# A macaron block on one core: the last pair of row tiles worked tile by tile, one product placed earlier, and the last rows stored in three pieces

## Chip, core and metric

The kernel runs on one core of a Trainium2 chip. The metric is the device time of one execution in microseconds. Before the change the median of three runs is 283.27 us (283.02 to 283.32).

## What is computed

The input x is 8 sequences of 512 rows of 128 numbers. Three layers follow each other, each added to x: half a gated feed-forward layer, a causal attention, and half the same feed-forward layer again. Each begins with a normalisation of the rows. In the feed-forward layer both operands of each product are first rounded to a 4-bit grid in blocks of 16 numbers:

```python
def fp4_quant_dequant(x):                  # blocks of 16 along the last axis
    scale = max(max|block| / 6, 1e-12)
    idx = searchsorted(MID, |block / scale|)
    return GRID[idx] * sign(block) * scale
def fp4_linear(x, w): return einsum('bsk,nk->bsn', quant(x), quant(w))
gate = fp4_linear(x, w_gate); y = fp4_linear(x, w_up)     # 128 -> 352
return fp4_linear(silu(gate) * y, w_down)                 # 352 -> 128
x = x + 0.5 * ffn(norm(x)); x = x + attention(norm(x)); x = x + 0.5 * ffn(norm(x))
```

## The kernel before

All rows stay on the chip, in `resid` (128 partitions, 32 tiles of 128 columns, one tile for 128 rows; a sequence has four). The kernel is five programs, one for each engine, each with its own fixed order; semaphores alone hold them together. `run_layers` lists the order of the stages for every engine; at the end it runs `steps(last, 1, B + 1)`, the steps k = 1 to 9 of the last feed-forward layer. In that layer g = 8 + b counts the sequences, and n = 2g + j counts pairs of row tiles. So sequence 5 (b = 5) has the pairs 26 and 27, sequence 6 the pairs 28 and 29, sequence 7, the last, 30 and 31. The prediction calls pairs by these numbers.

The path of one pair is long and goes over all engines. PE makes `gate` (L1131) and `up` (L1139) into the banks `b_g` and `b_u`, 352 columns for each of the two tiles. ACT takes the silu of the gate (L634), DVE multiplies it with the up product (`hidden`, L867). DVE takes the largest number of each block (L871), a scale (`h_down`, L881) and its inverse (`h_inverse`, L889). POOL multiplies the hidden rows with the inverse (`h_quotient`, L470). ACT squares that into the bank `b_s` (`h_square`, L644), and DVE makes the rounded grid in two instructions that read the bank: `h_add_magic` (L910) and `h_take_magic` (L918). POOL multiplies the grid with the scales, one instruction for each tile (`h_rescale`, L481). PE transposes (`h_transpose`, L1152), ACT copies (`h_copy`, L652), and PE makes the down product into the bank `b_d` (`down`, L1171), one quarter of the bank for each tile of a sequence.

A step k interleaves stages of several pairs. PE's step has the gates and ups of sequence k, the transposes and down product of pair j = 1 of sequence k - 2, then those of pair j = 0 of sequence k - 1. Steps 8 and 9 have no new sequence: step 8 has the transposes and down products of the pairs 29 and 30, step 9 those of pair 31.

When the four tiles of a sequence are down, ACT copies the bank to the buffer `down_out` (`down_copy`, L663), and POOL adds it to `resid` (`add_down`, L489), which lets SP store the sequence: one transfer of 256 KB (L377). For sequence 7 DVE adds the bank to `resid` itself (`finish_last`, L925) and SP stores it. In the first feed-forward layer PE instead adds the rows by a product with the identity ahead of the down product (L1167), and ACT copies the finished sum to `resid` (`ffn_finish`, L657). POOL's order in the last steps is: rescaling of pair 27, quotient 29, rescaling 28, quotient 30, add of sequence 5 (step 7); rescaling 29, quotient 31, rescaling 30, add of sequence 6 (step 8); rescaling 31 (step 9).

Of the kernel before, what the change touches and what calls it, by code (L numbers as in the profile page):

```python
# [7 lines left out]
ALU = mybir.AluOpType  # L8
# [3 lines left out]
P = 128  # L12
# [15 lines left out]
def macaron_kernel(nc, x, W_q, W_k, W_v, w_gate, w_up, w_down, out):  # L28
# [16 lines left out]
    with ExitStack() as ctx:  # L45
# [151 lines left out]
        s_rinv = sem("rinv_ready")  # L197
        s_att = sem("attention_done")
        s_out = sem("stored")

# [161 lines left out]
        @block.sync  # L362
        def _(sp):
            sp.dma_start(resid[:, 0:T, :], x_v[:, 0:T, :]).then_inc(s_x0, 16)
            sp.wait_ge(s_wzero, 2)
            sp.dma_start(w_raw[0][0:WR, :].rearrange("p (c k) -> p c k", c=WC),
                         w_gate.rearrange("(c p) k -> p c k", p=WR)).then_inc(s_w[0], 16)
            sp.dma_start(w_raw[1][0:WR, :].rearrange("p (c k) -> p c k", c=WC),
                         w_up.rearrange("(c p) k -> p c k", p=WR)).then_inc(s_w[1], 16)
            sp.dma_start(resid[:, T:2 * T, :], x_v[:, T:2 * T, :]).then_inc(s_x1, 16)  # L370
            sp.dma_start(w_raw[2][:, :], w_down).then_inc(s_w[2], 16)
            sp.dma_start(resid[:, 2 * T:, :], x_v[:, 2 * T:, :]).then_inc(s_x2, 16)
            for n, w in enumerate((W_q, W_k, W_v)):
                sp.dma_start(qkv_raw[:, n, :], w).then_inc(s_wqkv, 16)
            with sp.Fori(0, B) as b:
                sp.wait_ge(s_ffn, b + B + 1)
                sp.dma_start(out_v[:, bass.ds(b * T, T), :], tiles(b)).then_inc(s_out, 16)  # L377
            sp.wait_ge(s_out, 16 * B)


        @block.gpsimd
        def _(pool):
# [91 lines left out]

            def h_rescale(n, j, start):
                pool.wait_ge(s_hgrid, n + 1)
                pool.wait_ge(s_hns, n + 1)
                if not start:
                    pool.wait_ge(s_hT, 2 * n - 2)
                for t in range(2):  # L480
                    g.tensor_tensor(hq[:, j, t, 0:F].rearrange("p (n k) -> p n k", k=BLOCK),  # L481
                                    h_ngrid[:, j, t * F:(t + 1) * F].rearrange("p (n k) -> p n k", k=BLOCK),
                                    h_nscale[:, j, t * FB:(t + 1) * FB].unsqueeze(2)
                                    .to_broadcast([P, FB, BLOCK]), ALU.mult).then_inc(s_hq, 1)
# [6 lines left out]
            def ffn(base):  # L491
                def step(b, k, new_rows=True, parts=(0, 1, 2)):
# [4 lines left out]
                    if 0 in parts:  # L497
                        if pair(2 * k - 3):
                            h_rescale(2 * g - 3, 1, start and k == 2)
                        if x1:  # L500
                            pool.wait_ge(s_xsum, base + x1[0])
                            x_quotient(base + x1[0], x1[1])
                        if pair(2 * k - 1):
                            h_quotient(2 * g - 1, 1)
# [7 lines left out]
                    if 2 in parts:  # L512
# [5 lines left out]
                        if pair(2 * k):  # L518
                            h_quotient(2 * g, 0)
                        if seq(k - 2) and not start and k < B + 1:  # L520
                            add_down(b - 2)
# [39 lines left out]
        def _(act):  # L561
# [74 lines left out]
            def h_square(n, j, bank):  # L636
# [5 lines left out]
                else:  # L642
                    act.wait_ge(s_hgrid, n)
                s.activation(b_s[:, :, 0:F], h_v4[:, j, :].rearrange("p (t f) -> p t f", t=2), ACT.Square,  # L644
                             scale=ROUND_SQUARE ** 0.5).then_inc(s_hsq, 1)

            def h_copy(n, start):
                for t in range(2):
# [4 lines left out]

            def ffn_finish(n, b):

                act.wait_ge(s_down, 4 * n + 4)
                s.activation(tiles(b), b_d[:, :].rearrange("p (t d) -> p t d", t=T), ACT.Copy).then_inc(s_ffn, 1)  # L657

# [6 lines left out]
            def ffn(base):  # L665
                def step(b, k, new_rows=True, parts=(0, 1, 2)):
# [16 lines left out]
                    if 1 in parts:  # L683
                        if x1 and not start:
                            x_round_number(base + x1[0], 4 + x1[0])
                        if pair(2 * k - 3):
                            h_copy(2 * g - 3, False)
                        if pair(2 * k - 1):
                            h_square(2 * g - 1, 1, "rounded")
# [7 lines left out]
                        if pair(2 * k - 3) and start:  # L697
                            ffn_finish(g - 2, b - 2)
                        elif pair(2 * k - 3) and k < B + 1:
                            down_copy(g - 2)  # L700
# [94 lines left out]
        def _(dve):  # L795
# [117 lines left out]
            def h_take_magic(n, j, start):  # L913
                dve.wait_ge(s_hsum, n + 1)
                if not start:
# [3 lines left out]
                                       ALU.add, ALU.subtract).then_inc(s_hgrid, 1)  # L919

            def finish_last():

                dve.wait_ge(s_ffn, 2 * B - 1)
                dve.wait_ge(s_down, 8 * B)
                v.tensor_tensor(tiles(B - 1), b_d[:, :].rearrange("p (t d) -> p t d", t=T), tiles(B - 1),  # L925
                                ALU.add).then_inc(s_ffn, 1)

            def ffn(base):
                def step(b, k, new_rows=True, parts=(0, 1, 2)):
# [33 lines left out]
                    if 2 in parts:  # L963
                        if seq(k):
                            h_largest(2 * g, 0)
                        if pair(2 * k - 1):
                            h_add_magic(2 * g - 1, 1)
                        if seq(k):
                            h_down(2 * g, 0, start and k == 0)
                        if x1 and start:  # L970
                            x_take_square(x1[0])
                        elif x1:
                            x_take_magic(base + x1[0])
                        if pair(2 * k - 1):
                            h_take_magic(2 * g - 1, 1, start and k == 1)
                        if not start and k == B + 1:
                            finish_last()
                        if seq(k):
                            h_inverse(2 * g, 0, start and k == 0)
# [94 lines left out]
        def _(pe):  # L1074
# [66 lines left out]

            def h_transpose(n, j, start, after_gate):
                if start:
# [3 lines left out]
                for t in range(2):  # L1147
                    pe.wait_ge(s_hq, 2 * n + t + 1)
                    if not after_gate:
# [5 lines left out]
            def down(n, j, g, b, k, start):  # L1155

                for t in range(2):
                    if j == 0 and t == 0 and isinstance(g, int) and g == 0:
                        pe.wait_ge(s_qkc, 1)
                    elif j == 0 and t == 0 and (start or k == 0):  # L1160
                        pe.wait_ge(s_ffn, g)
                    elif j == 0 and t == 0:
                        pe.wait_ge(s_dout, k)
                    i = 2 * j + t
                    at = b_d[:, i * P:(i + 1) * P]
                    if start:
                        t_.matmul(at, ident[:, :], resid[:, bass.ds(b * T + i, 1), :], start=True, stop=False)  # L1167
                    pe.wait_ge(s_hqT, 2 * n + t + 1)
                    for c in range(FC):
                        r = P if c < FC - 1 else FLAST  # L1170
                        last = t_.matmul(at, hqT[0:r, t, c * P:(c + 1) * P], wdT[0:r, c, :],  # L1171
                                         start=not start and c == 0, stop=(c == FC - 1))
                    last.then_inc(s_down, 1)

            def ffn(base):
                def step(b, k, new_rows=True, parts=(0, 1, 2)):
# [6 lines left out]
                    if 1 in parts:  # L1183
                        if seq(k):
                            up(2 * g, 0, k % 2, start and k == 0)
                        if pair(2 * k - 3):
                            h_transpose(2 * g - 3, 1, False, seq(k))
# [135 lines left out]
```

## Time and profile before

| what | value |
|---|---|
| median of three runs | 283.27 us |
| profiled execution | 282.6 us, its span 280.8 us |
| PE busy, of the span | 85% |
| DVE busy | 79% |
| POOL busy | 75% |
| ACT busy | 65% |
| granted TensorE clock, mean | 0.991 |

The span runs from the first to the last instruction; the rest of an execution lies around it. A share of busy time is an average over three layers; the last steps have to be read by themselves, as an engine's queue there drains. Times in the views are from the start of the span.

### The profile page before, as it was taken

What the parts mean: (1) busy time and instruction counts of PE and PEld (TensorE: products, weight loads), DVE (VectorE), ACT (ScalarE), POOL (GpSimd) and SP (SyncE); (2) the same over time, 40 slices, a digit from 0 to 9 for tenths busy, and PEclk for the clock granted to TensorE, in tenths of its full rate; (3) what the DMA queues carried; (4) which work ended last, traced back from release to release, by engine and by line L of the source; (5) the groups of instructions that cost most, each with busy time, mean ns of one, the idle gap of its engine ahead of it and who ended that gap; (6) DMA issues with size and microseconds to landing.
All of it is one profiled execution on the core that took longest, in us unless ns stands there. A gap on an engine that the chain in (4) does not pass through costs nothing.

```text
span 280.8 us, 5202 instructions
## 1 busy us (share of the span) xinstructions
PE 239.2 (85%) x1423; PEld 180.2 (64%) x1423; DVE 222.4 (79%) x561; ACT 183.7 (65%) x416; POOL 210.9 (75%) x281
## 2 busy tenths in 40 slices
PE   0038789999999999999999999969699899899984
PEld 0024467777877769877777766855378568668673
DVE  3986999999999967427777897558999898988770
ACT  2546776776777555765568987775567757755651
POOL 5778797977979997445657799436788898896591
PEclk9999999999999999999999999999799999999998
DMA  5800000000000000000000000000000110011012
GB/s 160 244 0 1 1 1 2 0 1 0 0 0 2 0 1 2 0 0 4 1 2 1 4 0 0 2 1 1 0 2 4 35 37 24 18 37 34 6 37 75
DMA packets 7390, 5.21 MB, mean 19 GB/s; under 512 B 262, under 2 KB 6598, under 8 KB 7366
## 3 DMA queue, kind: packets, MB, share of 16 engines
q1 hardware_dynamic: 7366, 4.93, 6.2%
q8 instruction: 10, 0.16, 0.3%
q14 instruction: 14, 0.11, 0.1%
HBM read 2.83 MB, written 2.10 MB: 18 GB/s over the span
## 4 chain that ended last, share of the span: by engine, by line
PE 30%; POOL 24%; DVE 18%; issue 18%; ACT 5%; POOLq 1%; DVEq 0%; ACTq 0%
PE b_d L1171 6%; POOL hq L481 5%; PE b_s L1209 4%; PE b_g L1131 4%; PE b_u L1139 3%; DVE hid L867 3%; POOL h_v L470 3%; PE b_g L1235 3%; POOL resid L489 3%; POOL x_sum L458 2%; POOL xq L463 2%; DVE h_ngrid L918 2%; DVE ffn_norm_stats L836 2%; POOL late_xq L463 2%; POOL x_v L450 2%
## 5 line engine op out<-in xcount | busy, mean ns | idle before, releaser
L1131 PE MATMUL b_g<-wguT,xqT 128*128 128x352 f32 x128 | 46.2, 483 | 8.4 <-ACT hqT L652 4.5
L470 POOL TENSOR_TENSOR h_v<-hid,h_inv 128x704 f32<-128x704 f32 x32 | 44.4, 1388 | 11.2 <-DVE h_inv L889 10.9
L1171 PE MATMUL b_d<-wdT,hqT 128*128 128x128 f32 (+1 forms) x384 | 51.8, 277 | 0.8 <-ACT hqT L652 0.7
L481 POOL TENSOR_TENSOR hq<-h_ngrid,h_nscale 128x352 f32<-128x352 f32 x64 | 49.4, 794 | 1.7 <-DVE h_ngrid L918 1.5
L1171 PEld LDWEIGHTS b_d<-wdT,hqT 128*128 128x128 f32 (+1 forms) x384 | 47.2, 191 | 3.9 <-ACT hqT L652 1.0
L1139 PE MATMUL b_u<-wguT,xqT 128*128 128x352 f32 x128 | 46.1, 484 | 0.8 <-DVE hid L867 0.7
L652 ACT ACTIVATE hqT<-b_g 128x384 f32<-128x384 f32 x64 | 28.1, 487 | 13.7 <-PE b_g L1152 13.6
L1131 PEld LDWEIGHTS b_g<-wguT,xqT 128*128 128x128 f32 x128 | 22.3, 193 | 21.2 <-ACT hqT L652 7.3
L867 DVE TENSOR_TENSOR hid<-sg,b_u 128x704 f32<-128x704 f32 x32 | 27.7, 865 | 8.8 <-PE b_u L1139 7.6
L1139 PEld LDWEIGHTS b_u<-wguT,xqT 128*128 128x128 f32 x128 | 24.0, 198 | 14.5 <-DVE hid L867 3.3
L590 ACT ACTIVATE xn<-resid,ffn_norm_nmean_rstd,ffn_norm_rstd 128x128 f32<-128x128 f32 (+1 forms) x64 | 26.8, 484 | 8.3 <-POOL ffn_norm_nmean_rstd L436 8.3
L910 DVE SCALAR_TENSOR_TENSOR h_sum<-b_s,h_v 128x704 f32<-128x704 f32 x32 | 27.5, 859 | 4.5 <-ACT b_s L644 4.5
L634 ACT ACTIVATE sg<-b_g 128x704 f32<-128x704 f32 x32 | 24.0, 750 | 10.4 <-PE b_g L1131 10.3
L1152 PEld LDWEIGHTS b_g<-ident,hq 128*128 128x128 f32 x192 | 22.4, 143 | 12.7 <-issue 4.8
L1152 PE MATMUL b_g<-ident,hq 128*128 128x128 f32 x192 | 28.1, 280 | 2.3 <-ACT sg L634 1.2
L871 DVE TENSOR_REDUCE h_amax<-hid 128x44 f32<-128x704 f32 x32 | 28.3, 884 | 0.8
L918 DVE SCALAR_TENSOR_TENSOR h_ngrid<-b_s,h_sum 128x704 f32<-128x704 f32 x32 | 28.3, 885 | 0.4
L644 ACT ACTIVATE b_s<-h_v 128x704 f32<-128x704 f32 x32 | 24.4, 764 | 4.6 <-DVE h_ngrid L918 2.4
L1209 PE MATMUL b_s<-anT,aqT 128*128 128x128 f32 (+3 forms) x64 | 23.2, 449 | 1.7 <-ACT probs L744 1.7
L1019 DVE TENSOR_REDUCE nmax<-b_s 128x1 f32<-128x128 f32 (+3 forms) x32 | 15.2, 476 | 10.8 <-PE b_s L1210 7.5
L1235 PE MATMUL b_g<-av,probsT 128*128 128x128 f32 x160 | 23.2, 276 | 0.1
L458 POOL TENSOR_TENSOR x_sum<-x_magic,x_v 128x512 f32<-128x512 f32 x11 | 14.4, 1309 | 10.4 <-ACT x_magic L622 10.0
(109 smaller groups left out, 467.7 us busy)
## 6 DMA issues: line engine op xcount, KB each, us to landing
out<-resid SPq DMA_DIRECT2D x8, 256.0 KB, 2.3
resid<-L_attn_x SPq DMA_DIRECT2D x2, 256.0 KB, 3.9
w_gate_raw<-L_ffn_w_gate SPq DMA_DIRECT2D x1, 176.0 KB
w_up_raw<-L_ffn_w_up SPq DMA_DIRECT2D x1, 176.0 KB
w_down_raw<-L_ffn_w_down SPq DMA_DIRECT2D x1, 176.0 KB, 5.1
qkv_raw<-L_attn_W_q SPq DMA_DIRECT2D x1, 64.0 KB, 8.1
qkv_raw<-L_attn_W_k SPq DMA_DIRECT2D x1, 64.0 KB, 3.7
qkv_raw<-L_attn_W_v SPq DMA_DIRECT2D x1, 64.0 KB, 3.8
```

The source lines that it names most:

```text
L470: g.tensor_tensor(h_v4[:, j, :].rearrange("p (n k) -> p n k", k=BLOCK), hid[:, j, :, :].rearrange("p t (n k) -> p (t n) k", k=BLOCK), h_in ...
L481: g.tensor_tensor(hq[:, j, t, 0:F].rearrange("p (n k) -> p n k", k=BLOCK), h_ngrid[:, j, t * F:(t + 1) * F].rearrange("p (n k) -> p n k", ...
L652: s.activation(hqT[:, t, :], b_g[:, t, 0:FC * P], ACT.Copy).then_inc(s_hqT, 1)
L867: v.tensor_tensor(hid[:, j, :, :], sg[:, j, :, :], b_u[:, :, 0:F], ALU.mult).then_inc(s_h, 1)
L871: v.tensor_reduce(h_amax[:, j, :, 0:4], hid[:, j, :, :].rearrange("p t f -> p (t f)").rearrange("p (a c k) -> p a c k", c=4, k=BLOCK), AX. ...
L918: v.scalar_tensor_tensor(halves(h_ngrid, j), b_s[:, :, 0:F], ROUND_BASE, halves(h_sum, j), ALU.add, ALU.subtract).then_inc(s_hgrid, 1)
L1131: last = t_.matmul(b_g[:, t, 0:F], xqT[:, par, c * P:(c + 1) * P], wguT[:, 0, :], start=True, stop=True)
L1139: last = t_.matmul(b_u[:, t, 0:F], xqT[:, par, c * P:(c + 1) * P], wguT[:, 1, :], start=True, stop=True)
L1152: last = t_.transpose(b_g[:, t, c * P:(c + 1) * P], hq[:, j, t, c * P:(c + 1) * P], ident[:, :])
L1171: last = t_.matmul(at, hqT[0:r, t, c * P:(c + 1) * P], wdT[0:r, c, :], start=not start and c == 0, stop=(c == FC - 1))
L1209: t_.matmul(b_s[:, i % 2, 0:w], aqT[:, par, i * P:(i + 1) * P], anT[:, par, 0:w], start=True, stop=False)
L1235: last = t_.matmul(b_g[:, par, i * P:(i + 1) * P], probsT[:, i % 2, c * P:(c + 1) * P], av[:, par, c, :], start=(c == 0), stop=(c == i))
```

## The change

Four things are done, all in the last feed-forward layer.

In step 7 PE's up product of pair 31 is placed ahead of the down product of pair 27, and DVE's inverse of pair 30 ahead of `h_take_magic` of pair 29.

Sequence 6 is finished as in the first layer: identity products on PE (L1167's form) and ACT's `ffn_finish` into `resid`; its `add_down` on POOL goes. The `add_down` of sequence 5 moves from step 7 to step 9, behind POOL's rescaling of the first tile of pair 31.

Pair 31 is worked by tiles: two quotients on POOL, two squares on ACT into `b_u`, two roundings on DVE of two instructions each; the first tile is rescaled by POOL, the second by DVE. The down product of its first tile goes to the bank `b_x`, that of the second to `b_s`.

SP stores sequence 6, then sequence 5, then the last sequence in three pieces: two tiles, one tile, one tile, each after a DVE add of its own.

```diff
             sp.dma_start(resid[:, 2 * T:, :], x_v[:, 2 * T:, :]).then_inc(s_x2, 16)
...
-            with sp.Fori(0, B) as b:
+            with sp.Fori(0, B - 3) as b:
                 sp.wait_ge(s_ffn, b + B + 1)
                 sp.dma_start(out_v[:, bass.ds(b * T, T), :], tiles(b)).then_inc(s_out, 16)
-            sp.wait_ge(s_out, 16 * B)
+            sp.wait_ge(s_before_last, 1)
+            sp.dma_start(out_v[:, (B - 2) * T:(B - 1) * T, :], tiles(B - 2)).then_inc(s_out, 16)
+            sp.wait_ge(s_ffn, 2 * B - 2)
+            sp.dma_start(out_v[:, (B - 3) * T:(B - 2) * T, :], tiles(B - 3)).then_inc(s_out, 16)
+            for part, (t, n) in enumerate(((0, 2), (2, 1), (3, 1))):
+                at = (B - 1) * T + t
+                sp.wait_ge(s_last, part + 1)
+                sp.dma_start(out_v[:, at:at + n, :], resid[:, at:at + n, :]).then_inc(s_out, 16)
+            sp.wait_ge(s_out, 16 * (B + 2))
...
+            def last_h_quotient(n):
+                pool.wait_ge(s_hinv, n + 1)
+                for t in range(2):
+                    g.tensor_tensor(h_v4[:, 1, t * F:(t + 1) * F].rearrange("p (n k) -> p n k", k=BLOCK),
+                                    hid[:, 1, t, :].rearrange("p (n k) -> p n k", k=BLOCK),
+                                    h_inv[:, 1, t * FB:(t + 1) * FB].unsqueeze(2).to_broadcast([P, FB, BLOCK]),
+                                    ALU.mult).then_inc(s_hv, 1)
+
-            def h_rescale(n, j, start):
+            def h_rescale(n, j, start, some=(0, 1)):
...
-                for t in range(2):
+                for t in some:
...
-                        if pair(2 * k - 3):
+                        if not start and k == B + 1:
+                            h_rescale(2 * g - 3, 1, False, (0,))
+                            add_down(b - 4)
+                        elif pair(2 * k - 3):
                             h_rescale(2 * g - 3, 1, start and k == 2)
...
-                        if pair(2 * k - 1):
+                        if not start and k == B:
+                            last_h_quotient(2 * g - 1)
+                        elif pair(2 * k - 1):
                             h_quotient(2 * g - 1, 1)
...
-                        if seq(k - 2) and not start and k < B + 1:
+                        if seq(k - 2) and not start and k < B - 1:
                             add_down(b - 2)
...
+            def last_h_square(n):
+                for t in range(2):
+                    act.wait_ge(s_hv, n + 1 + t)
+                    s.activation(b_u[:, t, 0:F], h_v4[:, 1, t * F:(t + 1) * F], ACT.Square,
+                                 scale=ROUND_SQUARE ** 0.5).then_inc(s_hsq, 1)
+
...
-                        if pair(2 * k - 1):
+                        if not start and k == B:
+                            last_h_square(2 * g - 1)
+                        elif pair(2 * k - 1):
                             h_square(2 * g - 1, 1, "rounded")
...
                         if pair(2 * k - 3) and start:
-                            ffn_finish(g - 2, b - 2)
-                        elif pair(2 * k - 3) and k < B + 1:
+                            ffn_finish(g - 2, b - 2, s_ffn)
+                        elif k == B:
+                            ffn_finish(g - 2, b - 2, s_before_last)
+                        elif pair(2 * k - 3) and k < B:
                             down_copy(g - 2)
...
+            def round_last(n):
+
+                dve.wait_ge(s_hq, 2 * n - 2)
+                for t in range(2):
+                    cols = slice(t * F, (t + 1) * F)
+                    dve.wait_ge(s_hsq, n + 1 + t)
+                    v.scalar_tensor_tensor(h_sum[:, 1, cols], b_u[:, t, 0:F], ROUND_BASE, h_v4[:, 1, cols],
+                                           ALU.add, ALU.add).then_inc(s_hsum, 1)
+                    dve.wait_ge(s_hsum, n + 1 + t)
+                    v.scalar_tensor_tensor(h_ngrid[:, 1, cols], b_u[:, t, 0:F], ROUND_BASE, h_sum[:, 1, cols],
+                                           ALU.add, ALU.subtract).then_inc(s_hgrid, 1)
+                dve.wait_ge(s_hgrid, n + 2)
+                dve.wait_ge(s_hns, n + 1)
+                dve.wait_ge(s_hT, 2 * n - 2)
+                v.tensor_tensor(hq[:, 1, 1, 0:F].rearrange("p (n k) -> p n k", k=BLOCK),
+                                h_ngrid[:, 1, F:2 * F].rearrange("p (n k) -> p n k", k=BLOCK),
+                                h_nscale[:, 1, FB:2 * FB].unsqueeze(2).to_broadcast([P, FB, BLOCK]),
+                                ALU.mult).then_inc(s_hq_dve, 1)
+
             def finish_last():
 
-                dve.wait_ge(s_ffn, 2 * B - 1)
-                dve.wait_ge(s_down, 8 * B)
-                v.tensor_tensor(tiles(B - 1), b_d[:, :].rearrange("p (t d) -> p t d", t=T), tiles(B - 1),
-                                ALU.add).then_inc(s_ffn, 1)
+                for done, bank, t, n in ((8 * B - 2, b_d[:, 0:2 * P], 0, 2), (8 * B - 1, b_x[:, 0:P], 2, 1),
+                                         (8 * B, b_s[:, 0, 0:P], 3, 1)):
+                    at = (B - 1) * T + t
+                    dve.wait_ge(s_down, done)
+                    v.tensor_tensor(resid[:, at:at + n, :], bank.rearrange("p (t d) -> p t d", t=n),
+                                    resid[:, at:at + n, :], ALU.add).then_inc(s_last, 1)
...
+                        if not start and k == B - 1:
+                            h_inverse(2 * g, 0, False)
...
-                        if seq(k):
+                        if seq(k) and (start or k < B - 1):
                             h_inverse(2 * g, 0, start and k == 0)
...
-                    pe.wait_ge(s_hq, 2 * n + t + 1)
+                    if last_pair and t == 1:
+                        pe.wait_ge(s_hq_dve, 1)
+                    else:
+                        pe.wait_ge(s_hq, 2 * n + t + 1)
...
+                before_last = not start and k == B - 2
...
+                    elif j == 0 and t == 0 and k == B - 1:
+                        pe.wait_ge(s_before_last, 1)
...
-                    if start:
+                    if not start and k == B - 1 and j == 1:
+                        pe.wait_ge(s_hgrid, n)
+                        at = (b_x[:, 0:P], b_s[:, 0, 0:P])[t]
+                    if start or before_last:
                         t_.matmul(at, ident[:, :], resid[:, bass.ds(b * T + i, 1), :], start=True, stop=False)
...
+                        if not start and k == B - 1:
+                            up(2 * g + 1, 1, k % 2, False)
                         if pair(2 * k - 3):
                             down(2 * g - 3, 1, g - 2, b - 2, k - 2, start)
-                        if seq(k):
+                        if seq(k) and (start or k < B - 1):
                             up(2 * g + 1, 1, k % 2, False)
```

## Rows read from the trace of the kernel before

**Rows 1.** Chain of waits, 264 to 276 us: start, us, engine, tile, line.
```profile
264.57 0.43 DVE h_inv L889
...
266.41 1.27 POOL resid L489
267.68 0.82 POOL hq L481 x2
...
272.26 1.26 POOL resid L489
...
274.27 0.75 POOL hq L481
```

**Rows 2.** Timeline of PE, 261 to 277 us: start, us, engine, line, operation, tiles, count.
```profile
261.82 1.45 PE L1131 MATMUL b_g<-wguT,xqT 128*128 128x352 f32 x4 [0.25 <-ACT hqT L652]
263.11 1.50 PE L1171 MATMUL b_d<-wdT,hqT 128*128 128x128 f32 x12
264.45 1.35 PE L1139 MATMUL b_u<-wguT,xqT 128*128 128x352 f32 x4
265.63 0.82 PE L1152 MATMUL b_g<-ident,hq 128*128 128x128 f32 x6
266.80 1.58 PE L1171 MATMUL b_d<-wdT,hqT 128*128 128x128 f32 x12 [0.34 <-ACT hqT L652]
...
274.32 0.55 PE L1152 MATMUL b_g<-ident,hq 128*128 128x128 f32 x3
275.06 0.55 PE L1152 MATMUL b_g<-ident,hq 128*128 128x128 f32 x3 [0.19 <-POOL hq L481]
275.45 1.68 PE L1171 MATMUL b_d<-wdT,hqT 128*128 128x128 f32 x12
```

**Rows 3.** Timeline of ACT, 264 to 276 us.
```profile
264.65 0.60 ACT L663 ACTIVATE down_out<-b_d 128x512 f32<-128x512 f32 x1 [0.45 <-PE b_d L1171]
266.16 0.87 ACT L652 ACTIVATE hqT<-b_g 128x384 f32<-128x384 f32 x2 [0.92 <-PE b_g L1152]
...
274.91 0.49 ACT L652 ACTIVATE hqT<-b_g 128x384 f32<-128x384 f32 x1 [1.77 <-PE b_g L1152]
```

**Rows 4.** Timeline of DVE, 263 to 278 us.
```profile
263.77 0.89 DVE L918 SCALAR_TENSOR_TENSOR h_ngrid<-b_s,h_sum 128x704 f32<-128x704 f32 x1
...
272.27 0.89 DVE L918 SCALAR_TENSOR_TENSOR h_ngrid<-b_s,h_sum 128x704 f32<-128x704 f32 x1
277.23 0.69 DVE L925 TENSOR_TENSOR resid<-b_d,resid 128x512 f32<-128x512 f32 x1 [4.07 <-PE b_d L1171]
```

**Rows 5.** Groups by shape, whole span: shape, count, busy us, mean ns, idle before.
```profile
L1001 DVE SCALAR_TENSOR_TENSOR resid<-b_g,rinv,resid 128x128 f32<-128x128 f32 x32 | 8.9, 340 | 1.2 <-PE b_g L1235 1.2
L579 ACT ACTIVATE wguT<-b_g 128x352 f32<-128x352 f32 x2 | 0.9, 463 | 2.3 <-PE b_g L1082 2.3
L824 DVE SCALAR_TENSOR_TENSOR w_sum<-w_sq,w_v 128x352 f32<-128x352 bf16 x1 | 0.5, 491 | 0.0
```

**Rows 6.** Timeline of PE in the first layer, 58 to 62 us.
```profile
58.59 0.38 PE L1167 MATMUL b_d<-resid,ident 128*128 x2
...
60.37 1.35 PE L1139 MATMUL b_u<-wguT,xqT 128*128 128x352 f32 x4
```

**Rows 7.** Timeline of POOL and DVE, 242 to 245 us.
```profile
242.44 1.53 POOL L481 TENSOR_TENSOR hq<-h_ngrid,h_nscale 128x352 f32<-128x352 f32 x2
...
243.49 1.03 DVE L894 TENSOR_TENSOR x_ngrid<-x_magic,x_sum 128x512 f32<-128x512 f32 x1
```

**Rows 8.** SP's last issue; transfers, 277.2 to 281.2 in 40 slices.
```profile
278.13 0.38 SPq L377 DMA_DIRECT2D out<-resid  x1
...
GB/s 0 0 0 0 0 0 0 0 0 0 0 0 0 0 0 0 0 0 97 287 302 282 297 282 292 292 287 185 21 0 0 0 0 0 0 0 0 0 0 0
...
out<-resid SPq DMA_DIRECT2D x1, 256.0 KB, 2.3
```

**Rows 9.** Transfers at the start, 9 to 15 us in 40 slices.
```profile
GB/s 287 287 287 300 287 273 287 314 273 287 273 314 287 266 317 277 263 304 270 249 266 246 219 208 150 147 116 82 79 10 0 0 0 0 0 0 0 0 0 0
```

More of the change, by code:

```diff
@@ L198, in macaron_kernel @@
         s_att = sem("attention_done")
+        s_hq_dve = sem("last_hq_by_vector")
+        s_before_last = sem("sequence_before_last_finished")
+        s_last = sem("last_sequence_parts_finished")
         s_out = sem("stored")
@@ L652, in h_copy, with ffn_finish @@
                     s.activation(hqT[:, t, :], b_g[:, t, 0:FC * P], ACT.Copy).then_inc(s_hqT, 1)
-            def ffn_finish(n, b):
+            def ffn_finish(n, b, signal):
                 act.wait_ge(s_down, 4 * n + 4)
-                s.activation(tiles(b), b_d[:, :].rearrange("p (t d) -> p t d", t=T), ACT.Copy).then_inc(s_ffn, 1)
+                s.activation(tiles(b), b_d[:, :].rearrange("p (t d) -> p t d", t=T), ACT.Copy).then_inc(signal, 1)
             def down_copy(n):
@@ L965, in step @@
                             h_largest(2 * g, 0)
-                        if pair(2 * k - 1):
+                        if not start and k == B:
+                            round_last(2 * g - 1)
+                        elif pair(2 * k - 1):
                             h_add_magic(2 * g - 1, 1)
@@ L973, in step @@
                             x_take_magic(base + x1[0])
-                        if pair(2 * k - 1):
+                        if pair(2 * k - 1) and (start or k < B):
                             h_take_magic(2 * g - 1, 1, start and k == 1)
@@ L1140, in up, with h_transpose @@
                 last.then_inc(s_up, 1)
-            def h_transpose(n, j, start, after_gate):
+            def h_transpose(n, j, start, after_gate, last_pair=False):
                 if start:
@@ L1171, in down @@
                         last = t_.matmul(at, hqT[0:r, t, c * P:(c + 1) * P], wdT[0:r, c, :],
-                                         start=not start and c == 0, stop=(c == FC - 1))
+                                         start=not start and not before_last and c == 0,
+                                         stop=(c == FC - 1))
                     last.then_inc(s_down, 1)
@@ L1186, in step @@
                         if pair(2 * k - 3):
-                            h_transpose(2 * g - 3, 1, False, seq(k))
+                            h_transpose(2 * g - 3, 1, False, seq(k), not start and k == B + 1)
                         if seq(k):
                             gate(2 * g + 1, 1, g, k % 2, "silu" if k < 2 else "copied")
+                        if not start and k == B - 1:
+                            up(2 * g + 1, 1, k % 2, False)
                         if pair(2 * k - 3):
                             down(2 * g - 3, 1, g - 2, b - 2, k - 2, start)
-                        if seq(k):
+                        if seq(k) and (start or k < B - 1):
                             up(2 * g + 1, 1, k % 2, False)
```

## Prediction

> **What bounds the kernel now.** I read the page first, then the chain of waits from 264 us on, then one engine after another over the same stretch. The page's busy shares (PE 85%, DVE 79%, POOL 75%) say little here: the change touches only the last 20 us, and what it is worth is decided there. In the chain of that stretch POOL carries nearly every step up to 275 us: the add that finishes sequence 5 (1.27), then the two products that rescale pair 29, the quotient of pair 31, the rescaling of pair 30, the add that finishes sequence 6 (1.26), and the second rescaling product of pair 31 at 274.27 [rows 1]. So pair 31 is late because POOL is a queue, and two adds of 1.27 that no pair needs stand in it. After POOL come PE's last block (transposes, down product, end at 275.45 + 1.68 = 277.13 [rows 2]), one add over four tiles on DVE (277.23 to 277.92 [rows 4]) and the store of 256 KB (issued at 278.13, landing 2.3 later [rows 8]). The profiled execution took 282.6 with a span of 280.8; the median of the timed runs is 283.27. I make the sum against 282.6 and carry its difference over to 283.27.
>
> **The second bound, just under the first.** PE and ACT run a loop of their own for each pair: transposes, copies by ACT, down product, next transposes. From rows: copies start 0.53 after six transposes begin (265.63 to 266.16) or 0.59 (274.32 to 274.91); the down product starts 0.64 or 0.54 after the copies (266.16 to 266.80, 274.91 to 275.45); it holds PE 1.34 until the next product can start (263.11 to 264.45) [rows 2, 3], about 1.4 with waits inside. That is some 2.55 for each pair. POOL's relief is worth only what this loop lets through, and the sum below follows the loop.
>
> **Up product of pair 31 ahead of the down product of pair 27.** The gate of pair 31 starts at 261.82 and the next product 1.29 later [rows 2]. The up product now stands there, at 263.11 for 264.45 before: 1.34 earlier. The down product starts 1.18 later (an up product's pitch, 264.45 to 265.63), so the transposes of pair 28 stay at 265.63, and PE loses nothing. What is late next: ACT's copy of the down bank for sequence 5, at 264.65 before [rows 3], waits for this product and moves to about 265.83; it ends at 266.43, and the copies of pair 28 queued behind it start at about 266.32 instead of 266.16, as ACT begins an instruction some 0.1 before the last one is out. Cost 0.16 on the loop. The hidden product of pair 31 gains less than 1.34, since DVE is busy until about 265.1, but it isn't the limit later.
>
> **Inverse of pair 30 ahead of a rounding half of pair 29.** It moves from 264.57 [rows 1] to about 263.9, ahead of the instruction at 263.77 [rows 4]; that one ends some 0.45 later, at 265.1. Its reader, POOL's rescaling of pair 29, comes after the quotient of pair 30, which now runs from 264.4 to 265.75. Gain 0.68 on POOL, cost nothing.
>
> **The two adds.** The add for sequence 5 leaves the place before the rescaling of pair 29: that starts at about 265.7 instead of 267.64, 1.9 earlier (0.68 and 1.27). The add for sequence 6 vanishes: PE adds the rows by a product with the identity, and ACT copies the bank straight into the rows, where it copied it to a buffer before (same 0.60). The quotient of pair 31 in two halves costs 2 x 0.765 instead of 1.39 (the price of a half is that of a rescaling product, 1.53 for two [rows 7]); it starts at 267.6 when its inverse is ready. The rescaling of pair 30 waits for DVE's rounding, which waits for ACT's square behind the copies of pair 28 (267.1 to 267.85), and comes at about 269.75 to 271.3.
>
> **Identity products, four tiles of sequence 6.** The first layer has the same form: a down pair with them starts at 58.59 and the next product at 60.37, 1.78 for 1.34 without [rows 2, 6]. That is 0.44 a pair, 0.22 a tile. The first of each pair stands ahead of the wait for ACT's copy and is hidden by it; without that cover it costs 0.22. The second lies on the loop: 0.22 for pair 28 and 0.22 for pair 29.
>
> **The loop, summed.** Pair 28: copies 266.32, down 266.96, PE free at 266.96 + 1.4 + 0.22 = 268.6. Pair 29, whose operands have been ready since 267.3: transposes 268.6, copies 269.1, down 269.7, PE free at 271.3, product out at 271.5. Pair 30: transposes at 271.3 (operands at 270.5 and 271.3); ACT must first finish sequence 6 (271.5 to 272.1), so its copies start at 272.05, about 0.2 later than alone; down 272.64, PE free at 274.04. Pair 31: transposes 274.04, where the first half began at 274.32 and the second waited till 275.06 for POOL [rows 1, 2]; copies 274.63, down 275.17, out at 275.17 + 1.58 = 276.75. Against 277.13 the gain is 0.38: nearly all that POOL gives back (two adds, 2.5) is eaten by the loop.
>
> **Pair 31 by tiles.** Its squares follow the copies of pair 29 on ACT at 269.95 and take about 0.46 each (0.463 for a copy of 352 columns, [rows 5]). DVE's four half-size rounding instructions aren't in the trace; bounds are 0.44 (half of the 0.89 of a whole one [rows 4]) and 0.89 each, and I take 0.52, near the 0.491 of a form of 352 columns [rows 5]. The first half is rounded at 271.5, POOL rescales it till 272.3; the second at 272.55, and DVE asks for its own rescaling product then. At 0.89 each the second would come at 274.0, still before PE asks.
>
> **A collision on DVE.** At 272.3 POOL starts the moved add of sequence 5, 1.27 long. Where DVE had a product of two SBUF tiles to do beside a POOL product, it did not share: the x_ngrid product issued at 243.49 took 1.03, and POOL's two products beside it ended at 243.97; 0.55 later the DVE product ended [rows 7]. So DVE's rescaling half will stand until about 273.55 and end near 273.95. PE wants it when the first half's transposes are through, at about 274.4. Hidden, with 0.45 to spare; its bounds are nothing and, without the cover, 1.0 (the wait itself). The Trainium skill's page SBUF — State Buffer, section Who interferes with whom, says that a VectorE instruction with two SBUF inputs and a GpSimd instruction that reads SBUF exclude each other for the whole of the one issued first; it speaks against this change, and by it the price is the rival below.
>
> **The end.** The last add covers one tile, 0.34 by the widest row of that size [rows 5], instead of 0.69; with 0.1 ahead of it as now, DVE ends at 277.19 for 277.92. The other parts' adds come earlier, while PE still works. Of the last store, 256 KB moved for about 0.91 us at some 290 GB/s, beginning 0.9 after the issue and landing 0.4 after the last byte [rows 8]. 64 KB at that rate move for 0.23: a gain of 0.68, with 0 and 0.68 as bounds; I take 0.68, as the row shows the time to be that of the bytes. By the Trainium skill's page DMA: Bandwidth & Descriptors, section Anatomy of one DMA — SWDGE (gpsimd) path, a transfer costs 2.0 us and its bytes at 436 GB/s, which would make this 0.45 and the total 282.1.
>
> SP now issues five stores from 272.2 on (sequence 6, then 5 at about 273.75, then the three parts near 274.8, 276.1 and 277.4), 0.38 each [rows 8], so none waits for SP; they move 0.9, 0.9, 0.45, 0.23 and 0.23, and fit.
>
> Sum: 0.38 (loop) + 0.35 (shorter add) + 0.68 (store) = 1.41. The profiled execution would be 281.2; on the median, 283.27 - 1.41 = 281.86, forecast 281.8, with 281.1 to 282.5 as its own range (0.7 down if the pauses of the loop close up, 0.7 up if the store gives nothing).
>
> **Rivals.** *Collision uncovered*: the DVE half comes after PE wants it, by a rounding half that is longer or an add that starts later. For it: POOL's add is put directly ahead. Against: 0.45 of cover. With bounds 0 and 1.0, about 0.5 is lost: 282.3. Chance 0.12.
>
> *Store of fixed price*: the last transfer costs as before whatever its size. For it: 1.3 of its 2.3 are spent ahead of and behind the bytes. Against: [rows 8]. 282.5, chance 0.10.
>
> *The loop stretches*: each of the four down blocks loses about 0.25, by the identity products that aren't hidden and by weights that can't be loaded ahead of a wait. For it: the two starts after copies differ by 0.10 already. Against: the first layer's 1.78 has the same waits. 281.86 + 1.0 = 282.9, no change. Chance 0.10.
>
> *Slower*: the stores of SP's queue finish one after another. Place: the queue, from 272.2 on; price, 2.3 for each of 256 KB, 1.85 for 128 KB and 1.6 for 64 KB: landings at 274.6, 276.9, 278.75, 280.35 and 281.95, for 280.45 now: 1.5 slower, 284.8. It decides as soon as the store of sequence 5, put behind that of sequence 6, hasn't landed when the first part is issued. Against: at the start loads issued one after another move at 250 to 310 GB/s with no pause between them [rows 9]. Chance 0.08.
>
> **Chances.** Forecast 0.60, the rivals 0.12, 0.10, 0.10 and 0.08. What a measurement of this kernel can tell from no change is 0.2%, so faster is below 282.70: the forecast and the first two rivals, 0.80 after 0.02 for their upper tails; same 0.12; slower 0.08. The range, 280.9 to 282.9, leaves out the slower case and some 0.08 of tails.
>
> **What would show it.** Right: the add of sequence 5 gone from before pair 29 on POOL and its rescaling near 265.7; transposes of pair 31 six in a row near 274.0, and the wait before its copies on PE, not POOL; DVE's rescaling half stretched to over 1 us beside POOL's add; a last DVE add of about 0.3 ending near 277.2; and a last transfer of under 0.3. Wrong: transposes of pair 31 split by a wait for DVE; a last transfer that lands 2.3 after issue as now; a DVE end at or after 277.9.

## Result, and the profile after

The changed kernel takes 281.66 us (281.43 to 282.55) against 283.27 (282.58 to 283.63), a ratio of 0.9959 with a 95% interval of 0.9946 to 0.9972: 0.8 to 1.5 us faster, clear of the 0.2% that count as no change. The forecast was 281.8.

The profiled execution after the change took 282.55, only 0.05 below before's 282.6, with a span of 280.2, 0.6 below before's 280.8; both are less than the medians show. The reason for the span lies at the start: in this execution everything up to the last gate product, that of pair 31, came about 1.1 us later than in the execution before. The time also holds what lies outside the span, 2.35 here and 1.8 before. So I compare tails: from the start of the last gate product (261.82 in [rows 2], 262.91 after) to the end of the span. Before 280.8 - 261.82 = 18.98, after 17.29: 1.69 shorter. A tail shows what happens inside the span; what an execution spends outside it is not in there, so this isn't yet the gain in time.

PE after the change, its timeline from that product on (start, us, line, tiles, count):

```profile
262.91 1.45 PE L1190 MATMUL b_g<-wguT,xqT 128*128 128x352 f32 x4 [0.25 <-ACT hqT L682]
264.20 1.35 PE L1198 MATMUL b_u<-wguT,xqT 128*128 128x352 f32 x4
265.38 1.50 PE L1239 MATMUL b_d<-wdT,hqT 128*128 128x128 f32 x12
266.72 0.82 PE L1214 MATMUL b_g<-ident,hq 128*128 128x128 f32 x6
267.57 0.49 PE L1235 MATMUL b_d<-resid,ident 128*128 128x128 f32 x2
267.96 0.94 PE L1239 MATMUL b_d<-wdT,hqT 128*128 128x128 f32 x6
268.73 0.39 PE L1235 MATMUL b_d<-resid,ident 128*128 128x128 f32 x2
...
275.10 0.82 PE L1214 MATMUL b_g<-ident,hq 128*128 128x128 f32 x6
276.26 0.91 PE L1239 MATMUL b_x<-wdT,hqT 128*128 128x128 f32 x6 [0.34 <-ACT hqT L682]
277.01 0.83 PE L1239 MATMUL b_s<-wdT,hqT 128*128 128x128 f32 x6
```

The up product now stands ahead of the down product, as [rows 2] had it behind. The transposes of pair 31 are six in a row at 275.10; in [rows 2] they were two threes, the second waiting for POOL. The last product is out at 277.84, 14.93 after the gate product's start, where before it was 277.13 - 261.82 = 15.31: the 0.38 of the sum.

The chain of waits at the end (start, us, what) says who sets that:

```profile
272.56 0.02 ACT resid L687
...
273.06 0.50 ACT hqT L682
273.55 0.14 issue
273.69 1.57 PE b_d L1239 x12
275.26 0.34 PE b_g L1214 x3
275.61 0.02 issue
275.63 0.50 ACT hqT L682
276.13 0.14 issue
276.26 0.91 PE b_x L1239 x6
277.17 0.68 PE b_s L1239 x6
```

Where [rows 1] named POOL at nearly every step, PE and ACT now hand the work to each other alone. DVE's and POOL's last steps, in their timelines:

```profile
273.40 1.27 POOL L508 TENSOR_TENSOR resid<-resid,down_out 128x512 f32<-128x512 f32 x1
273.60 1.45 DVE L969 TENSOR_TENSOR hq<-h_ngrid,h_nscale 128x352 f32<-128x352 f32 x1
...
277.88 0.29 DVE L980 TENSOR_TENSOR resid<-b_s,resid 128x128 f32<-128x128 f32 x1 [0.38 <-PE b_s L1239]
```

DVE's rescaling product is stretched to 1.45 and ends 0.38 after POOL's add, yet PE, which wants it at about 275.4, doesn't wait for it. The last add takes 0.29 where [rows 4] had 0.69, and ends at 278.17.

### The profile page after: what moved, and what is told of

It is laid out like the page before. It is cut to its first block, busy times and chain, and to the rows that moved or that the text cites. A ratio compares the mean times of both kernels' runs of the same rounds, so it can differ in the third digit from the quotient of the medians.

```text
span 280.2 us, 5209 instructions
## 1 busy us (share of the span) xinstructions
PE 239.4 (85%) x1431; PEld 181.1 (65%) x1431; DVE 224.5 (80%) x566; ACT 183.7 (66%) x417; POOL 209.1 (75%) x280
## 4 chain that ended last, share of the span: by engine, by line
PE 34%; POOL 21%; DVE 17%; issue 17%; ACT 6%; POOLq 0%; DVEq 0%; ACTq 0%
PE b_d L1239 8%; PE b_g L1190 4%; PE b_s L1280 4%; POOL hq L500 4%; PE b_u L1198 4%; PE b_g L1306 3%; DVE hid L901 3%; POOL x_sum L469 2%; POOL xq L474 2%; PE b_g L1214 2%; POOL h_v L481 2%; DVE h_ngrid L952 2%; DVE ffn_norm_stats L870 2%; PE b_d L1235 2%; POOL late_xq L474 2%
## 5 line engine op out<-in xcount | busy, mean ns | idle before, releaser
L1239 PE MATMUL b_d<-wdT,hqT 128*128 128x128 f32 x372 | 50.5, 277 | 0.8 <-ACT hqT L682 0.7
L481 POOL TENSOR_TENSOR h_v<-hid,h_inv 128x704 f32<-128x704 f32 x31 | 43.0, 1387 | 10.6 <-DVE h_inv L923 10.3
L500 POOL TENSOR_TENSOR hq<-h_ngrid,h_nscale 128x352 f32<-128x352 f32 x63 | 48.7, 793 | 2.7 <-DVE h_ngrid L952 2.3
L1239 PEld LDWEIGHTS b_d<-wdT,hqT 128*128 128x128 f32 x372 | 45.8, 191 | 3.7 <-ACT hqT L682 0.8
L944 DVE SCALAR_TENSOR_TENSOR h_sum<-b_s,h_v 128x704 f32<-128x704 f32 x31 | 26.7, 860 | 3.7 <-ACT b_s L668 3.7
L1214 PE MATMUL b_g<-ident,hq 128*128 128x128 f32 x192 | 27.2, 277 | 1.5 <-ACT sg L658 1.2
L952 DVE SCALAR_TENSOR_TENSOR h_ngrid<-b_s,h_sum 128x704 f32<-128x704 f32 x31 | 27.4, 884 | 0.4
L668 ACT ACTIVATE b_s<-h_v 128x704 f32<-128x704 f32 x31 | 23.7, 766 | 4.5 <-DVE h_ngrid L952 2.4
```

Source lines behind the costliest of these rows:

```text
L481: g.tensor_tensor(h_v4[:, j, :].rearrange("p (n k) -> p n k", k=BLOCK), hid[:, j, :, :].rearrange("p t (n k) -> p (t n) k", k=BLOCK), h_in ...
L952: v.scalar_tensor_tensor(halves(h_ngrid, j), b_s[:, :, 0:F], ROUND_BASE, halves(h_sum, j), ALU.add, ALU.subtract).then_inc(s_hgrid, 1)
L1214: last = t_.transpose(b_g[:, t, c * P:(c + 1) * P], hq[:, j, t, c * P:(c + 1) * P], ident[:, :])
```

## Experiments

Each kernel's line is read from its trace: when the last gate product starts, then how long after it the last DVE add ends, and the span. The difference of the last two is the store. Spans are rounded to 0.1. The kernels no_ident, only_six, late_add and sp_straight were executed once each (281.71, 281.18, 282.19 and 284.12 us), so of these only the tails are used.

| kernel | gate starts | last add ends after | span ends after |
|---|---|---|---|
| before | 261.82 | 16.10 | 18.98 |
| before, again | 263.81 | 16.10 | 18.99 |
| after | 262.91 | 15.26 | 17.29 |
| after, again | 261.83 | 15.25 | 17.27 |
| one_store | 261.91 | 15.25 | 17.99 |
| whole | 261.81 | 15.24 | 17.29 |
| up_back | 261.82 | 15.09 | 18.58 |
| minimal | 262.15 | 15.09 | 17.45 |
| only_six | 261.48 | 15.59 | 17.92 |
| no_ident | 262.90 | 14.86 | 16.90 |
| late_add | 262.58 | 15.24 | 17.22 |
| best2 | 262.11 | 14.64 | 16.59 |
| sp_straight | 263.49 | 16.11 | 18.81 |

**The two kernels again.** No edit.

> The changed kernel itself once more. I measure the tail, from the start of the last gate product (the one of pair 31) to the end of the span: 280.8 - 261.82 = 18.98 before, 280.2 - 262.91 = 17.29 after. In the first trace of the changed kernel everything up to that product was 1.09 us later than before, 0.95 of it since the first reduction of w_gate (5.96 before, 6.96 after). Theory A: that shift is drawn anew in each execution by the first loads and has nothing to do with the change; then the tail is 17.3 within 0.1 again, while the last gate product may start at about 261.9 or 262.9. Rival B: the change itself moved the start; then the first reduction stays near 6.96 and the last gate product near 262.9.

> The kernel before once more, for a second trace and its times beside its own. If the shift at the start is drawn anew in each execution, the tail (start of the last gate product to the end of the span) is 18.98 within 0.1 again, wherever the last gate product starts.

The tails repeat to 0.02, and the start moves in both kernels: the first reduction of w_gate began at 5.96 and 6.90 in the two traces of the kernel before, at 6.96 and 5.64 in those of the changed one (so 1.00 of the 1.09 between the two first traces), and the last gate product anywhere from 261.48 to 263.81 over the thirteen traces. So the shift isn't the change's; theory A holds. The second trace of the kernel before:

```profile
6.90 0.69 DVE L810 TENSOR_REDUCE w_amax<-w_gate_raw 128x32 f32<-128x512 f32 x1 [2.01 <-DMA w_gate_raw<-L_ffn_w_gate]
...
263.81 1.45 PE L1131 MATMUL b_g<-wguT,xqT 128*128 128x352 f32 x4 [0.25 <-ACT hqT L652]
```

Times: 0.9967 (0.9947 to 0.9988) for the changed kernel again, 0.9998 (0.9980 to 1.0016) for the kernel before against itself. This draw at the start is as large as the gain, which is why the tails decide below.

The times show less than the tails. For the changed kernel here the mean span is 1.38 shorter (279.63 over ten executions, 281.01 over the 31 of the kernel before beside them), but its time is on average 2.25 above its span (1.82 to 2.81), where that of the kernel before is 1.79 above (1.74 to 1.83). So some 0.46 of what the span gains is lost outside it, and 0.9 is left. The kernel before has such an execution too, one of ten in its second run (2.81).

**One store.** The three `dma_start` calls become one behind the third add:

```diff
-            for part, (t, n) in enumerate(((0, 2), (2, 1), (3, 1))): ...
+            sp.wait_ge(s_last, 3)
+            sp.dma_start(out_v[:, (B - 1) * T:, :], tiles(B - 1)).then_inc(s_out, 16)
```

> The three adds stay, but the last sequence is stored in one transfer of 256 KB when all three are through. Theory A (the bytes set the time of the last transfer): it moves for 0.91 instead of 0.23, tail 17.29 + 0.68 = 17.97. Rival (a transfer has a fixed price): tail 17.3 to 17.4.

17.99: the bytes set it, at 0.72 for 192 KB less. Its time was 0.9994 of before (0.9974 to 1.0013), although its tail is 0.99 shorter: the mean span is 0.59 shorter (280.42 for 281.01), and the time is on average 2.35 above it for 1.79. From the changed kernel's 0.9967 it is about 0.8 us away, of the size of the tail's 0.72, but the two intervals overlap. The changed kernel's last 64 KB in its second trace, 276.1 to 280.1 in slices of 0.1 us, are through in some 0.4 (the second of the two heaps):

```profile
GB/s 10 0 0 0 0 0 0 0 0 0 0 15 215 287 133 5 0 0 61 261 267 67 0 0 0 0 0 0 0 0 0 0 0 0 0 0 0 0 0 0
```

**SP's loop.** The store part was 2.88 before and is 2.03 after: 0.85, of which the bytes explain some 0.71. In [rows 8] the issue stands 0.21 after the add's end; in one_store 0.03. So in the kernel before the loop is written out:

```diff
-            with sp.Fori(0, B) as b:
+            for b in range(B):
```

> The kernel before, with SP's loop over the eight stores written out. From the last DVE add's end to the end of the span it takes 2.88 before and 2.02 after the change; 0.68 of the 0.86 is what one_store gives back (2.74). Theory A (the loop's register instructions stand between the wait and the issue, 0.21 after the add's end before and 0.03 after): 2.70. Rival (the rest is spread of the transfer): 2.88.

```profile
279.63 0.37 SPq L377 DMA_DIRECT2D out<-resid  x1
```

The add ends at 279.60, the issue starts at 279.63, and the span ends 2.70 after the add. The loop's instructions cost 0.18.

**Pair 31 in whole instructions.** `last_h_quotient`, `last_h_square` and `round_last` go, the pair is worked as the others are:

```diff
-                            h_rescale(2 * g - 3, 1, False, (0,))
+                            h_rescale(2 * g - 3, 1, False)
                             add_down(b - 4)
```

> Pair 31 is quantised, squared, rounded and rescaled in whole instructions as before the change, both rescaling products on POOL; the other parts of the change stay. Theory A (the loop of PE and ACT sets the end): square at 270.9 to 271.7, rounding to 273.5, rescaling 273.57 to 275.1 in the times of the changed kernel's trace, where PE asks for the halves at 274.99 and 275.35: tail 17.3 to 17.4, nothing lost. Rival (the work by tiles brings pair 31 to PE earlier and this is the gain): PE waits for the second half as before the change, tail 17.8 to 18.3.

17.29: nothing lost, and a time of 0.9970 (0.9941 to 0.9998). POOL's rescaling of pair 31 (third line) is done at 274.03, where PE's transposes start at 273.99 and need the second half 0.35 later:

```profile
267.52 1.39 POOL L481 TENSOR_TENSOR h_v<-hid,h_inv 128x704 f32<-128x704 f32 x1 [0.28 <-DVE h_inv L919]
269.76 1.53 POOL L500 TENSOR_TENSOR hq<-h_ngrid,h_nscale 128x352 f32<-128x352 f32 x2 [0.86 <-DVE h_ngrid L948]
272.50 1.53 POOL L500 TENSOR_TENSOR hq<-h_ngrid,h_nscale 128x352 f32<-128x352 f32 x2 [1.21 <-DVE h_ngrid L948]
```

The work by tiles on three engines, the largest part of the diff, brings nothing here.

**The up product back.**

```diff
-                        if not start and k == B - 1:
-                            up(2 * g + 1, 1, k % 2, False)
```

> The up product of pair 31 goes back behind the down product of pair 27; the other parts stay. Theory A (loop): the hidden product of pair 31 comes up to 0.9 later and nothing waits for it, while the copy of the down bank for sequence 5 no longer holds up the copies of pair 28, 0.16 to 0.7 earlier: tail 16.9 to 17.3, not longer. Rival (the early up product brings pair 31 forward): tail 17.8 to 18.2.

The last add ends 0.16 earlier (15.09): the early up product costs what was forecast. The span part of the expectation failed: its tail is 18.58, since the last store landed late in this one execution. Its transfers, 275.9 to 279.9:

```profile
GB/s 292 282 297 266 123 5 0 0 0 0 0 0 143 312 180 21 164 0 15 189 282 123 5 0 0 0 0 0 5 10 10 5 10 0 0 0 0 0 0 0
...
q8 instruction: 1, 0.02, 1.8%
```

A load of program code, 0.02 MB, falls into that window and takes 1.8% of 16 transfer engines over 4 us, that is 1.15 us of one; after the heap of the last store a trickle of 5 to 10 GB/s follows. The load stands in the slice at 277.5 (the 164), so it ends near 278.7, where the trickle starts. That one engine's share of the store waited behind the code load is the likely reading, and no more was tried. The time, 0.9964 (0.9942 to 0.9986), can't tell it from the changed kernel.

This trace also has the two products of the collision in the other order:

```profile
272.34 0.53 DVE L969 TENSOR_TENSOR hq<-h_ngrid,h_nscale 128x352 f32<-128x352 f32 x1
272.39 1.60 POOL L508 TENSOR_TENSOR resid<-resid,down_out 128x512 f32<-128x512 f32 x1
```

DVE's product is 0.05 ahead here and takes 0.53; now it is POOL's add that is stretched, to 1.60 for 1.27.

**Three parts back at once.** The edits of whole and up_back, and `h_inverse` of pair 30 in its old place.

> Three parts undone at once: pair 31 in whole instructions, its up product behind the down product, the inverse of pair 30 in its old place. Left of the change: the identity finish of sequence 6, the late add of sequence 5 and the three stores. Theory A (the loop of PE and ACT sets the end): POOL rescales pair 29 at 266.4 to 268.0, PE asks for it at 268.4, nothing else moves against the kernel with the up product back: last DVE add 15.09 after the last gate product's start, tail 17.1. Rival (the parts act together, each of them covers for the others): 0.5 to 1.2 longer, 17.6 to 18.3.

The last add ends at 15.09, so none of the three parts was cover for another. The tail is 0.3 longer than expected, as POOL now rescales both tiles first and its add of sequence 5 comes late: that store is issued at 275.98, and the four last transfers run back to back, 276.9 to 278.9, with the last piece at their end:

```profile
GB/s 0 0 0 0 0 0 0 0 0 159 307 297 251 276 317 317 276 287 277 292 287 297 272 272 287 272 297 185 21 0 0 0 0 0 0 0 0 0 0 0
```

Time 0.9951 (0.9933 to 0.9970).

**Only the finish of sequence 6.** As minimal, with the add of sequence 5 back ahead of the rescaling of pair 29.

> All parts on POOL undone but one: the add of sequence 5 is back ahead of the rescaling of pair 29, pair 31 in whole instructions, inverse and up product in their old places; left are the identity finish of sequence 6 and the three stores. Theory A: the transposes of pair 29 are late again (second half about 0.85 after the first's start), its down product starts as before the change and is 0.22 longer; transposes of pair 31 about 12.5 after the last gate product's start, where the changed kernel has 12.2 and the kernel before 12.5 and 13.2 for its two halves; last DVE add at 15.5 to 15.6, tail 17.5 to 17.7. Rival (the finish of sequence 6 alone is the gain): last DVE add at 15.1 to 15.25, tail 17.2 to 17.3.

The last add ends at 15.59, inside the expectation, and the rival falls. Pair 29 waits for POOL again:

```profile
268.14 0.55 PE L1205 MATMUL b_g<-ident,hq 128*128 128x128 f32 x3
268.89 0.55 PE L1205 MATMUL b_g<-ident,hq 128*128 128x128 f32 x3 [0.20 <-POOL hq L500]
```

The tail, 17.92, is 0.2 over it: SP's last issue took 0.69 for 0.35 in the changed kernel's second trace, for which I have no cause. A load of program code of 0.02 MB stands in this window too, from 276.5 for some 0.9; that it held up the issue isn't shown. PE's last product is out 15.26 after the gate product, 0.05 better than before: the finish by PE alone gives back what it costs. Against minimal (14.76) the moved add of sequence 5 is worth 0.50.

**Without identity products.** `before_last` is false throughout; the old rows are missing from sequence 6.

> The changed kernel without the identity products: the old rows of sequence 6 are left out of its sum. Theory A: the second product of each pair stood on the loop, 0.22 each; pair 31's transposes start at 274.01 - 0.44 = 273.6 in the times of the second trace of the changed kernel, and their second half then waits 0.1 for DVE's rescaling product, which stands behind POOL's add until 273.96: tail 17.27 - 0.35 = 16.9. Rival (the products are hidden in the wait for the copies): 17.3.

16.90, and the last add 0.39 earlier: the products stand on the loop with 0.39 to 0.40 of their 0.44. The wait for DVE that was expected to eat a part doesn't come: the six transposes of pair 31 are in a row at 274.69.

**The add of sequence 5 behind DVE's product.**

```diff
+                            pool.wait_ge(s_hq_dve, 1)
                             add_down(b - 4)
```

> The changed kernel with POOL's add of sequence 5 held until DVE has rescaled the last tile. Theory A (a DVE product of two SBUF tiles stands behind the POOL instruction beside it): DVE's rescaling product takes about 0.5 instead of 1.45, and the tail stays 17.3, since PE asks for its tile only 1.4 after the copies of pair 30. Rival (this product takes 1.45 by its own form): it stays 1.45.

```profile
273.26 0.53 DVE L970 TENSOR_TENSOR hq<-h_ngrid,h_nscale 128x352 f32<-128x352 f32 x1
```

0.53 for 1.45, tail 17.22: the stretch was POOL's add, and it was hidden.

**A version for the loop.** No identity products; DVE adds sequence 6 from the bank; pair 30's down products go to `b_x`; POOL rescales both tiles of pair 31:

```diff
+            # DVE, at the end of round_last, in place of its rescaling product
+            dve.wait_ge(s_down, 8 * B - 4)
+            v.tensor_tensor(tiles(B - 2), b_d[...], tiles(B - 2), ALU.add).then_inc(s_before_last, 1)
...
-            at = (b_x[:, 0:P], b_s[:, 0, 0:P])[t]              # pair 31
+            at = b_x[:, i * P:(i + 1) * P]                     # pair 30
+            at = (b_d[:, 0:P], b_s[:, 0, 0:P])[t]              # pair 31
...
                             h_rescale(2 * g - 3, 1, False, (0,))
+                            h_rescale(2 * g - 3, 1, False, (1,))
                             add_down(b - 4)
```

> A version made for the loop: no identity products; DVE adds the down bank of sequence 6 to the rows itself, between the rounding of pair 31 and the last adds; so ACT's copy of the bank goes too; the down products of pair 30 go to bank b_x and need not wait for it; POOL rescales both tiles of pair 31 and then adds sequence 5, so no DVE product of two SBUF tiles stands beside it. Theory A: the loop loses 0.44 (identity products) and 0.2 (ACT's finish ahead of the copies of pair 30); transposes of pair 31 at 273.3 for 274.01, tail 17.27 - 0.7 = 16.6. Rival (pair 30 or 31 isn't ready so early, POOL and DVE bound again): 17.0 to 17.3.

```profile
272.24 1.60 PE L1234 MATMUL b_x<-wdT,hqT 128*128 128x128 f32 x12
273.68 0.82 PE L1209 MATMUL b_g<-ident,hq 128*128 128x128 f32 x6
```

Tail 16.59, 0.7 below the changed kernel; 0.62 of it is there at the end of the last add (14.64 for 15.26), where 0.64 was worked out from the loop. The down product of pair 30 starts 10.13 after the last gate product, for 10.78 after the change (273.69 - 262.91), and the transposes of pair 31 follow 11.57 for 12.19. 280.69 us, 0.9910 of before (0.9876 to 0.9944): the fastest of all here.

## Why the prediction came out as it did

Put on the time of before by the 1.09 of the start, the trace after the change meets the working of the loop closely. Rescaling of pair 29: forecast 265.7, measured 266.81 - 1.09 = 265.72. Transposes of pair 31: 274.04, measured 274.01. Last product out: 276.75, measured 276.75. DVE's half-size rounding instructions took 0.51 to 0.53 where 0.52 was taken from bounds of 0.44 and 0.89. The collision was placed, sized (end near 273.95, measured 275.05 - 1.09 = 273.96) and called hidden; late_add shows cause and cover. There the Trainium skill's rule (SBUF — State Buffer, Who interferes with whom) agrees with the trace: the product issued 0.2 after POOL's ended 0.38 after it.

The early up product's price, 0.16, is up_back's 0.16. The identity products were taken at 0.44 on the loop, and no_ident gives 0.39. The inverse moved as forecast, and minimal, where it is undone with two other parts, shows that the loop gains nothing from it.

The step that missed is *the end*. The last add was taken at 0.34 with 0.1 ahead of it; it took 0.29 with 0.04 ahead, so the term is 0.46 (0.79 from PE's last result, whose time is modelled in the profile, to the add's end before, 0.33 after) and not 0.35. The store was sized at 0.68 by its bytes, which one_store shows to be right (0.72). The Trainium skill's fit for a transfer issued by gpsimd (DMA: Bandwidth & Descriptors, Anatomy of one DMA — SWDGE (gpsimd) path) would have made it 0.45; SP issues these, and the measurement decides. But the prediction counted only what the transfer moves, and not what SP does between the wait and the issue: the loop that the change writes out for the last stores cost 0.18 (sp_straight). So the sum, 0.38 + 0.35 + 0.68 = 1.41, was 0.38 + 0.46 + 0.85 = 1.69 in the tails.

The time for the profiled execution, 281.2, missed for two causes that the prediction took as fixed: the start (1.09 later) and the part of the time outside the span (2.35 for 1.8, 0.55 more). With the 0.28 that the end gave beyond the sum, 281.2 + 1.09 + 0.55 - 0.28 = 282.56, for 282.55 measured. That the median, 281.66, lies so near the forecast of 281.8 is in part luck: the end gave 0.28 more than the sum, and the time outside the span grew by some 0.3 to 0.5 (on average 2.08 in the seven executions of the result and 2.25 in the ten of the changed kernel again, for 1.79 before).

The rivals: the collision wasn't uncovered, the store's price isn't fixed, the loop didn't stretch, and stores don't finish one after another. The mechanism behind the slower rival is half there, though: in minimal, where a 256 KB store was issued late, the last piece stood behind it for some 0.3.

What the forecast did not say, and the runs do: of the change's parts, the work by tiles, the earlier inverse and (within 0.05) the finish of sequence 6 by PE and ACT are worth nothing, the early up product costs 0.16, and the gain is the moved add of sequence 5 (0.50), the shorter last add (0.46), the smaller last store (0.71) and SP's straight code (0.18). These add up to the tail's 1.69.

## What to carry to other kernels

When work is taken off the engine at the head of the chain, lay out the next loop with its own durations before counting the gain: here 2.5 us off POOL were worth 0.4, and each instruction that relief put on PE and ACT (identity products, a copy ahead of other copies) took nearly its full price from that (0.39 of 0.44, and 0.16). At a kernel's end the path is the last add, the issue and the bytes of the last transfer: cut all three, and keep earlier stores from landing in the same 2 us.

Compare short stretches from a common event in two traces when the gain is smaller than the spread of the times. Then look at what the times hold beyond the span: here it gave back 0.3 to 0.5 of the 1.69.

## What was not expected of the hardware

The first 36 us of the same kernel differ by up to 2 us between executions. In the second trace of the kernel before, 0.94 came from the load of w_gate (reduction at 6.90 for 5.96); that it was 0.8 later at 28 us and 2.0 later at 36 goes with four gate products that took 2.72 at 28.25, for 1.45 at 27.46 in the first trace:

```profile
28.25 2.72 PE L1131 MATMUL b_g<-wguT,xqT 128*128 128x352 f32 x4 [0.81 <-ACT sg L634]
```

The clock is shown as 1.00 there in both, but that early it doesn't fit the products: in the first trace four of the same form take 2.55 at 24.11 and 1.45 at 27.46, both under 1.00. And sp_straight's trace, whose last gate product is late too (263.49), has a like group, and its page shows the clock falling in the same stretch (the fifth slice of 40, 28.2 to 35.3 us):

```profile
27.95 2.39 PE L1131 MATMUL b_g<-wguT,xqT 128*128 128x352 f32 x4 [1.86 <-ACT sg L634]
...
PEclk9999799999999999999999999999899999999998
```

Granted there is 0.50 from 28.4 to 31.6 us, the lower of the two levels (1.2 of 2.4 GHz), when the group had just started, with PE idle for 1.86 before it. That the second trace of the kernel before ran at that level too is likely by the length of its products; its view doesn't show it, so this isn't shown.

The part of the time outside the span has a companion in the traces. Six of them (after, again, one_store, whole, minimal, late_add) show a load of program code of 0.02 MB behind the end of the span, 1.7 us behind it in the first two, and these times are 1.99 to 2.80 above their spans. The seven others show none there, and theirs are 1.74 to 1.91 above. In two of the seven, up_back and only_six, a load came before the end instead, and their tails were longer than expected. That the load is what lengthens an execution isn't shown, as no kernel was run that moves it.
